# Second layer of a four-layer network as one block, with its next stage's loads begun early

**Trace summary.** One profiled execution on the slowest core, in us unless ns is written; L12 is line 12 of the kernel. 1 busy time (PEld: TensorE's weight loads), 2 busy tenths in 40 slices (PEclk: granted clock), 3 DMA queues, 4 the chain that ended last, 5 costly groups with the idle time before them and its releaser, 6 DMA issues. The chain is left out here.

```text
span 4273.5 us, 57459 instructions
## 1 busy us (share of the span) xinstructions
PE 3827.7 (90%) x19776; PEld 2677.7 (63%) x19776; DVE 2246.5 (53%) x4756; ACT 1604.6 (38%) x2985; POOL 789.9 (18%) x441
## 2 busy tenths in 40 slices
PE   7999589998999989879999899997969988748996
PEld 2333278887788867668888788876723333235663
DVE  5777255556555555355555555555356666322331
ACT  2777433322333222133222332223126666613342
POOL 2221121111211112121111211113122232220000
PEclk8999799999999999989999899998979999879998
DMA  6675321010111001120110210101065555246663
GB/s 193 193 206 161 109 58 45 22 44 26 44 45 40 27 28 50 45 89 28 39 44 6 65 44 23 44 5 63 26 192 148 164 157 146 73 147 152 155 162 88
DMA packets 258954, 362.84 MB, mean 85 GB/s; under 512 B 29216, under 2 KB 139200, under 8 KB 258256
## 3 DMA queue, kind: packets, MB, share of 16 engines
q1 hardware_dynamic: 239216, 341.96, 28.1%
q10 hardware_dynamic: 19584, 18.88, 1.3%
HBM read 255.59 MB, written 105.17 MB: 84 GB/s over the span
## 5 line engine op out<-in xcount | busy, mean ns | idle before, releaser
L1374 DVE TENSOR_REDUCE l_nmax<-l_R 128x2 f32<-128x1024 f32 x512 | 608.7, 1220 | 287.3 <-PE l_R L1167 285.6
L1883 ACT ACTIVATE l_probs<-l_S,l_nmax 128x257 f32<-128x257 f32 x512 | 244.4, 477 | 1064.4 <-DVE l_nmax L1990 1064.4
L1285 ACT ACTIVATE l_pT<-l_R 128x1024 f32<-128x1024 f32 x512 | 510.8, 1025 | 213.3 <-PE l_R L1178 208.7
L1990 DVE TENSOR_REDUCE l_nmax<-l_S 128x1 f32<-128x257 f32 x512 | 214.7, 419 | 244.6 <-PE l_S L1813 241.5
L1813 PE MATMUL l_S<-l_k,l_q 128*128 128x257 f32 x1024 | 305.7, 379 | 4.1 <-DVE l_q L1972 4.1
L1475 PE MATMUL l_G<-l_wv_hi,l_ctx_hi 128*128 128x256 f32 x1024 | 300.6, 294 | 0.0
L1167 PE MATMUL l_R<-l_ks,l_qs 48*128 48x512 f32 (+1 forms) x1024 | 236.4, 464 | 62.6 <-ACT l_pT L1285 23.6
L1476 PE MATMUL l_G<-l_wv_lo,l_ctx_hi 128*128 128x256 f32 x1024 | 284.1, 277 | 0.0
L1477 PE MATMUL l_G<-l_wv_hi,l_ctx_lo 128*128 128x256 f32 x1024 | 284.0, 277 | 0.0
L1929 POOL TENSOR_TENSOR l_wq_lo<-l_raw_wq,l_wq_hi 128x1024 fp32r<-128x1024 f32 x32 | 76.2, 2381 | 1045.3 <-ACT l_wq_hi L1869 1045.3
L1831 PE MATMUL l_V<-l_pT,l_v 128*128 128x256 f32 x1024 | 265.0, 381 | 3.3 <-DVE l_pT L2004 3.3
(11 more groups left out here) (208 smaller groups left out, 8240.1 us busy)
## 6 DMA issues: line engine op xcount, KB each, us to landing
l_parts<-l_hi SPq DMA_DIRECT2D x128, 256.0 KB, 3.2
l_qs<-l_parts SPq DMA_DIRECT2D x64, 384.0 KB
l_ks<-l_parts SPq DMA_DIRECT2D x64, 384.0 KB
l_parts<-l_lo SPq DMA_DIRECT2D x64, 256.0 KB, 5.8
l_o_rows<-l_oT SPq DMA_DIRECT2D x64, 256.0 KB, 8.1
l_raw_wk<-in_L_xattn_wk_dram SPq DMA_DIRECT2D x32, 512.0 KB
l_raw_wv<-in_L_xattn_wv_dram SPq DMA_DIRECT2D x32, 512.0 KB, 7.1
l_raw_wq<-in_L_xattn_wq_dram SPq DMA_DIRECT2D x32, 512.0 KB
```

The source lines that it names most:

```text
L1285: act.activation(pT[:, k % NP, :, :], ring[ring_at["E", n, u] % RING][:, :, :], ACT.Exp, scale=SCALE).then_inc(expd, 1)
L1374: dve.tensor_reduce(nmax[:, hp // 4, hp % 4, :, qt], ring[ring_at["S", n + 1, u] % RING][:, :, :], AX.X, ALU.max, negate=True)\
L1883: act.activation(probs[:, s % 4, :], S[s % 2][:, 0:KEYS], ACT.Exp, bias=nmax[:, s % 4:s % 4 + 1], accum_out=rsum[:, s % 4:s % 4 + 1]).then ...
L1990: dve.tensor_reduce(nmax[:, s % 4:s % 4 + 1], S[s % 2][:, 0:KEYS], AX.X, ALU.max, negate=True).then_inc(maxed, 1)
```

**Timings so far.**

| what | us |
|---|---|
| three runs: median (lowest to highest) | 4279.42 (4275.36 to 4283.13) |
| the profiled execution: time, span | 4275.28, 4273.5 |
| PE busy, share of the span, mean granted clock | 3827.7, 90%, 0.941 |
| DVE, ACT, POOL busy | 2246.5, 1604.6, 789.9 |
| first attention, start of a group's weight split on GpSimd, two groups in a row | 708.24, 769.89 |
| first transfer of the second layer, first DVE statistics of x | 509.83, 530.47 |
| last PE and last DVE work of the first attention begin | 1055.95, 1056.38 |
| table load for the root, and the root (ACT), as the second attention starts | 1.28, 0.30 |
| last DVE work of the first MLP begins; store of x of this half issued | 1797.49, 1798.21 |
| next half: first context transfer, load of x issued | 1807.83, 1816.99 |
| last MLP: store of x issued; first transfer of the third layer | 3095.35, 3103.65 |

**Reference program.**

```python
def _cross_attention(q_in, kv_in, wq, bq, wk, bk, wv, bv, wo, bo, bias_k, bias_v):
    qh = (q_in @ wq + bq).reshape(b, q_len, H, K)
    kh = (kv_in @ wk + bk).reshape(b, t, H, K)
    vh = (kv_in @ wv + bv).reshape(b, t, H, K)
    kh = jnp.concatenate([kh, broadcast(bias_k)], axis=1)
    vh = jnp.concatenate([vh, broadcast(bias_v)], axis=1)
    weights = jax.nn.softmax(einsum('bqhk,bthk->bhqt', qh, kh) / sqrt(K), axis=-1)
    return einsum('bhqt,bthk->bqhk', weights, vh).reshape(b, q_len, H * K) @ wo + bo

x = x + _cross_attention(_layer_norm(x, ln1), xf_1, ...)
x = x + _cross_attention(_layer_norm(x, ln2), xf_2, ...)
h = _layer_norm(x, ln_mlp)
return x + jax.nn.gelu(h @ w_fc1 + b_fc1, approximate=False) @ w_fc2 + b_fc2
```

**Patch.** The eight phases become one block. Buffers are allocated once and laid over each other: the MLP's weights lie in those of the attentions, the context's tokens in the queries and values, the GELU's output in the probabilities. Semaphores count on through the phases, so that every wait names a total. Each engine goes through its own sequence without a meeting, and a phase's first work waits for the buffers and data that it uses. The sequence of transfers is changed: the first weights of an attention or MLP are issued when the buffers come free in the phase before; the second half's context is loaded during the first MLP and turned between the last four products of that MLP; x is stored and loaded again in two pieces of four tiles. Keys of an attention's first group are projected ahead of the turning of x. At the very start the context's eight tiles are issued without waits, then constants and weights, and x last. The core of the diff:

```diff
-        def take_in(half):
-
-            with ExitStack() as c:
-                sem, sbp, psum = names(c)
-                tok = sbp("tok", [P, 4, DIM])
-                T = psum("T", [P, 2, KT, P])
...
+        raw_all = sb("raw", [P, 4, 1024])
+        w_all = sb("w", [P, 8, 1024], F32R)
+        q_all, v_all = sb("q", [P, 2, 1024]), sb("v", [P, 2, 1024])
+        k_all = sb("k", [P, 2, 2 * 2 * KEYS])
+        oT_all = sb("oT", [P, 4, 1024], F32R)
+        act1 = sb("act1", [P, 2, 4, DIM], F32R)
+        probs = sb("probs", [P, 4, KEYS])
...
+        raw1, raw2 = four(raw_all[:, 0:2, :]), four(raw_all[:, 2:4, :])
+        w1 = [four(w_all[:, 2 * x:2 * x + 2, :]) for x in range(2)]
+        w2 = [four(w_all[:, 4 + 2 * x:6 + 2 * x, :]) for x in range(2)]
+        act_out = [[four(oT_all[:, 2 * x:2 * x + 2, :]) for x in range(2)], [act1[:, x, :, :] for x in range(2)]]
+        ctok = [four(a[:, :, :])[:, i, :] for a in (q_all, v_all) for i in range(4)]
+        pT_two = [pT[:, i, :, :].rearrange("p c n -> p (c n)") for i in range(2)]
...
+        H, Y = [G[0], G[1], S[0], S[1]], [T[0], T[1], V[0], V[1]]
...
             def statistics(self, dve):
+                    if self.which == 0 and t % 4 == 0:
+                        dve.wait_ge(x_in[t // 4], 16 * (self.ni // 3 + 1))
+                    elif self.which:
+                        dve.wait_ge(o_added, 4 * STEPS * (2 * (self.ni // 3) + self.which) + min(t - 7, 0))
...
+            def load_ctx(half):
+                for t in range(TT):
+                    sp.dma_start(ctok[t], cx[half * TT + t]).then_inc(ctok_in[t], 16)
...
+                for n in "kvqo" if isinstance(g, int) else KINDS:
...
+                        wait(sp, w_lo[n], GROUPS * ph)
+                        wait(sp, w1_lo if n in "qk" else w2_lo, FG * (ph // 2))
...
+            def attention(ph):
+                wait(sp, out_put, GROUPS * ph)
+                wait(sp, in_put, GROUPS * ph)
+                sp.dma_start(cols[:, :, :], io[f"l1_cols{ph % 2}"]).then_inc(cols_in, 16)
+                weights(ph, 0)
+                NormX(3 * (ph // 2) + ph % 2).load(sp)
+                if ph == 0:
+                    for p in range(2):
+                        load_x(0, p)
+                with sp.Fori(1, GROUPS) as g:
+                    weights(ph, g)
+            def mlp(half):
+                def group(g):
+                    if isinstance(g, int) and g == 0:
+                        for n in "qk":
+                            sp.wait_ge(w_lo[n], GROUPS * 2 * (half + 1))
+                    gm(sp, w1_lo, half, g, 1, 0)
+                    sp.dma_start(raw1, w1_d[g]).then_inc(w1_in, 16)
+                    if isinstance(g, int) and g == 0:
+                        for n in "vo":
+                            sp.wait_ge(w_lo[n], GROUPS * 2 * (half + 1))
+                    gm(sp, w2_lo, half, g, 1, 0)
+                    sp.dma_start(raw2, w2_d[g]).then_inc(w2_in, 16)
+                group(0)
+                NormX(3 * half + 2).load(sp)
+                if half == 0:
+                    sp.wait_ge(scored, UN * STEPS * 2)
+                    sp.wait_ge(weighed, 4 * STEPS * 2)
+                    load_ctx(1)
+                with sp.Fori(1, FG) as g:
+                    group(g)
+            def hand_over(half):
+                for p in range(2):
+                    sp.wait_ge(added, FG * PER * half + (FG - 1) * PER + 4 * p + 4)
+                    sp.dma_start(tokens(x2, half, p), x_sb[:, 4 * p:4 * p + 4, :]).then_inc(stored[p], 16)
+                    if half == 0:
+                        sp.wait_ge(stored[p], 16)
+                        load_x(1, p)
+            sp.dma_start(ident[:, :], io["ident"]).then_inc(consts_in, 16)
+            load_ctx(0)
+            sp.dma_start(gam[:, :, :], io["l1_gam"]).then_inc(consts_in, 16)
+            sp.dma_start(bet[:, :, :], io["l1_bet"]).then_inc(consts_in, 16)
+            sp.dma_start(b1[:, :], io["l1_b1"]).then_inc(b1_in, 16)
+            attention(0)
+            attention(1)
+            mlp(0)
+            wait(sp, out_put, GROUPS * 2)
+            sp.dma_start(cols[:, :, :], io["l1_cols0"]).then_inc(cols_in, 16)
+            weights(2, 0)
+            hand_over(0)
+            NormX(3).load(sp)
+            with sp.Fori(1, GROUPS) as g:
+                weights(2, g)
+            attention(3)
+            mlp(1)
+            hand_over(1)
+            for p in range(2):
+                sp.wait_ge(stored[p], 32)
...
+            def take_in(half, t):
+                if half:
+                    pe.wait_ge(gelu, FG * PER)
+                pe.wait_ge(ctok_in[t], 16 * (half + 1))
...
+                def first(i):
                     if i >= 2:
+                        pw = FIRST[i - 2]
+                        put, per = PUT[pw[0]]
+                        pe.wait_ge(put, per * STEPS * ph + int(pw[1]) + 1)
+                    else:
+                        wait(pe, o_added, 4 * STEPS * ph - 1 + i)
+                    piece(0, FIRST[i], 0, i)
+                if ph == 2:
+                    pe.wait_ge(gelu, FG * PER)
+                pe.wait_ge(clo_put, TT * (ph // 2 + 1))
+                first(0)
+                first(1)
+                if ph == 2:
+                    pe.wait_ge(added, FG * PER)
+                wait(pe, unloaded, UN * STEPS * ph)
+                for t in range(2):
+                    norm.turn(pe, t)
+                first(2)
+                first(3)
...
+                                if half == 0 and isinstance(g, int) and g == FG - 1 and p == PAIRS:
+                                    take_in(1, 2 * t)
+                                    take_in(1, 2 * t + 1)
...
+            def w1_high(half, g):
+                act.wait_ge(w1_in, g * 16 + (16 + 16 * FG * half))
+                if isinstance(g, int) and g == 0:
+                    act.wait_ge(q_put, 2 * STEPS * 2 * (half + 1))
+                    act.wait_ge(k_put, 2 * STEPS * 2 * (half + 1))
+                gm(act, hidden, half, g, PER, 0)
+                act.activation(w1[0], raw1, ACT.Copy).then_inc(w1_hi, 1)
...
+                            if p == 1 and s == 3 and not more and ph % 2:
+                                w1_high(ph // 2, 0)
...
+                    if isinstance(g, int) and g == 0:
+                        w2_high(half, 0)
+                        norm.roots(act)
+                        for t in range(TT):
+                            norm.scale(act, t)
...
-        def phase(f, *args):
-
-            with nc.cleanup_on_exit():
-                f(*args)
-
-        for half in range(HALVES):
-            phase(take_in, half)
-            for a in range(2):
-                phase(attention, a)
-            phase(mlp, half)
...
         with nc.cleanup_on_exit():
             pair_layer(nc, io, "l0", io["x"], x1)
-        layer1(nc, io, x1, x2, ctx_stats)
+        with nc.cleanup_on_exit():
+            layer1(nc, io, x1, x2, ctx_stats)
         with nc.cleanup_on_exit():
```

More of the change, by code:

```diff
@@ L1466, in layer1 @@
     GROUPS = L1_HEADS // 2
+    STEPS = 2 * GROUPS
     GW = 2 * P
@@ new lines, in layer1 @@
+        n_bias_in, n_stat, n_var, n_root, n_inverted, n_normed, n_turned, n_scaled, n_hi, n_lo, n_biased = (
+            sem(f"norm_{n}") for n in ("bias_in", "stat", "var", "root", "inverted", "normed", "turned", "scaled", "hi", "lo", "biased"))
+        PROJ = [(0, "q0"), (1, "q1"), (2, "k0"), (3, "k1"), (4, "v0"), (5, "v1")]
+        FIRST = ["k0", "k1", "v0", "v1", "q0", "q1"]
+        OUT = [(5, "o0"), (6, "o1"), (6, "o2"), (7, "o3")]
+        LAST = STEPS - 1
+        PIECES = 10 * STEPS
@@ new lines, in number, with pieces, uses @@
+        def number(g, p):
+            return 2 * g + p if isinstance(g, int) else None
+        def pieces(g, p):
+            n = number(g, p)
+            out = [(s, what, p + 1) for s, what in PROJ] if n is None or n < LAST else []
+            return out + ([(s, what, p - 1) for s, what in OUT] if n is None or n > 0 else [])
+        def uses(ph, g, p, i, eng, s):
+            n = number(g, p)
+            start = 6 if n == 0 else 10 * LAST + 6 if n == LAST + 1 else None
+            if start is not None:
+                eng.wait_ge(s, PIECES * ph + start + i + 1)
+            else:
+                ge(eng, s, ph, g, p, 10, 2 + i + 1)
@@ new lines, in before, with run @@
+        def before(g, p, i):
+            own = pieces(g, p)
+            if i >= 2:
+                return own[i - 2][1:]
+            prev = pieces(g, p - 1)
+            return prev[i - 2][1:]
+        def run(eng, step):
+            for p in range(2):
+                step(0, p)
+            with eng.Fori(1, GROUPS - 1) as g:
+                for p in range(2):
+                    step(g, p)
+            for p in range(2):
+                step(GROUPS - 1, p)
+            step(GROUPS, 0)
@@ new lines, in run_mlp, with unit, units, there @@
+        def run_mlp(eng, group):
+            group(0)
```

(57 more changed lines are left out.)

1069 lines of the change are left out of this document (497 added, 572 removed).

**Estimate beforehand.** Stages were taken as bound by TensorE, phase meetings by its waits for weights or the layer norm's chain. Gains 16 + 24 + 26 + 1 + 3 = 70 us, taken to 66, gave 4213 us, range 4198 to 4236.

**After the run.** New time over old: 0.9844, so faster.

The changed kernel takes 4216.57 us (median of 4 runs, 4210.52 to 4224.47) against 4281.27 us (4 runs, 4275.36 to 4291.04) for the kernel before: a ratio of 0.9844, 95% interval 0.9829 to 0.9859. That is 64.7 us less, where 66 had been forecast. The profiled execution took 4220.62 us.

The account below looks back on a forecast made before the run.

Parts of the forecast that it names:

- TensorE waits for keys' weights, or for a root put behind the weight splits; both waits go: Where phases meet: keys' weights delayed the turning to 1073.29, the root behind the splits to 1607.02; both delays should end.
- Attention to attention: 8 us, twice: Between two attentions: with keys projected in the gap, the norm's chain sets the turning, at about 1065; 16 us saved.
- the 7.9 summed: Norm's chain between attentions: statistics 4.85, aggregation 0.6, table load and root 1.6, inverse and first tile 0.8 us.
- Attention to MLP: 12 us, twice: Into the MLP: weights split early, inverse at 1594 and turning at 1595 instead of 1607.02; 24 us saved.
- 4 us off for collisions: Whole kernel: sum of 70 us lowered to 66 because transfers and splits would collide with VectorE's chain.
- Between the halves: 26 us: First half's MLP to second half's attention: context turned early, half of x stored and loaded; turning at 1815.5, not 1841.46.
- Start 1 us, last store 3 us: Layer's ends: waits for x and constants eat most of the barrier's gain, leaving 1 us; halved last store gains 3.
- The change leaves the stages themselves alone: Inside the second layer's stages: bound by TensorE, one group each 61.65 us, not touched by the change.
- The other side of the forecast: Steady groups: new counters or strided GELU buffer add 2.5 us to 32 attention groups, 80 us, about 4290; slower, chance 0.03.

**Why the total was right and five of its terms were not.**

The main cause of the gain is that the weights of the next attention or MLP, and the next half's context, are loaded and split while the phase before still runs, so that at each meeting of phases only the layer norm's chain over x stands between the last sum and the first turning. With everything in one block but these loads held back until the last sum of the phase before, x handed over whole and the MLP's first split behind the attention, the kernel took 4269.8 us, where the changed one took 4216.57 and the kernel before 4281 to 4285; the second layer alone took 2590.1 us, against 2542.2 in the changed kernel and 2593.8 before. So beginning early is worth 48.0 us in the layer; in it the two pieces of x (9.0 us) and the cost of where the MLP's first split was put (9.2 us) about cancel. The block without it gained 20.9 us: 17.1 at the boundaries between phases and at the end, by cleanups and meetings that fell away and by small transfers that no longer stand ahead of the weights, and 3.8 at the start, where the first weights are asked for early in this kernel too. It lost 17.2 inside the attentions to another cause (below): 48.0 + 20.9 - 17.2 = 51.7, beside 51.6 measured.

Point by point:

- **TensorE waits for keys' weights, or for a root put behind the weight splits; both waits go:** right. The first turning of x came 7.4 and 7.2 us after the start of the last sum of the phase before, where it had come 16.9 and 21.2 us after. In the changed kernel the root waits for the statistics alone; held back, the loads put the weight splits ahead of it again into the MLP (the inverse waited 6.08 us for the root, 0.37 in the changed kernel).
- **Attention to attention: 8 us, twice:** 9.6 and 10.9, 20.5 in all instead of 16. The way from last sum to turning shrank by 9.5 us. The term that was mis-sized, the other way from the total, is the norm's chain from the start of the statistics to the turning: 6.8 us (1055.55 to 1062.36) instead of the 7.9 summed, since the table for the root, 1.28 us, was loaded ahead of the chain (at 1050.33) and only the root's 0.30 stands in it.
- **Attention to MLP: 12 us, twice:** the turning came 14.0 us closer to the last sum, but the stretch gained only 19.1 in all, both halves together, instead of 24. The step that failed is that the split of the MLP's first weights costs nothing where it was put. It stands in the attention's last step, where GpSimd's 4.54 us hold up VectorE: a scaling of 0.35 us took 2.99 and ended within 0.2 us of the split. TensorE waited 2.43 us for it and then ran at a granted clock of 0.56 for 3.5 us. With the split put behind the last step the way from the last attention split to the first of the last sums was 4.1 us shorter, the stretch gained 14.9 us a half instead of 9.6, and the layer took 9.2 us less (2542.2 to 2533.0), though the timed kernel did not get faster by it (4215.94). The Trainium skill, page "SBUF — State Buffer", section "Who interferes with whom", states such a lock between the two engines for the whole of an instruction, when VectorE works through two ports, and these rows agree. The prediction had taken 4 us off for collisions of that kind in the whole program; here they cost twice that.
- **Between the halves: 26 us:** 22.3. Turning of the second half's context came to lie in the MLP, and x went out and in by halves, as foreseen; from the end of the last sum it is 14.4 us to the turning, where 14.5 had been foreseen. The way up to the last sum grew by 2.7 us for the turnings laid between, where 3 had been foreseen. What no term had is the way behind the turning, from its start to the attention's next mark: 43.8 us before, 47.7 after, 3.9 us lost. GpSimd splits the queries' weights there (2.35 us) just as VectorE normalizes the first two tiles: 3.07 us, where it was 1.00. TensorE, 2.9 us without work before the turning, waits another 1.24 us in it, and its granted clock is 0.50 from 1798.9 to 1805.4 us, where before it was 1.00 in and behind the turning (1841.4 to 1845.6). With x handed over whole the stretch took 6.4 us more.
- **Start 1 us, last store 3 us:** 4.2 and 2.7. At the start TensorE did wait for the constants behind the context, as foreseen: its first turning came 9.8 us after the layer's first transfer instead of 4.3. But without a meeting the first attention's weights were asked for 6.3 us after it instead of 21.0, and GpSimd began to split them 4.0 us sooner (21.6 us after it instead of 25.6); the term for this was too small. With the later loads held back the start gained 3.8 us all the same. In one other trace of the same code the start took 2.7 us more, so its size is rough. With x stored whole the end took 2.6 us more, so halving the last store is what gained there.
- **The change leaves the stages themselves alone:** wrong, and the largest miss. The steady group of an attention went from 61.65 to 62.25 us, 17.2 us over the four attentions. The other side of the forecast had allowed for longer groups, but by counters and a strided buffer. The runs put it elsewhere: with nothing but the order of allocation put back, so that weights and attention outputs began at the bytes of before (117952 and 186976 instead of 118240 and 175616), the group took 61.72 us, the layer 17.3 us less and the kernel 4199.74. Inside the attentions 15.6 of the 17.2 us came back. TensorE had no gap in these groups and a granted clock of 1.00 in each of the traces. The same matmuls of the value projection took 277 ns before, 282 after and 278 with the old places. Why an address does that was not found: with both buffers on multiples of 64 bytes the group took 62.06.

So the layer gained 51.6 us where the terms said 66: the boundaries gave 68.8 of the 70 summed, by misses that cancel, and the longer attention groups took 17.2 back, nearly all of it by the addresses. The timed kernel gained 64.7. The other 13 us are not in the second layer's stretch: outside it the two traces differ by 3.1 us (1679.7 and 1676.6), the profiled execution of the kernel before was 6.0 us below the median of its runs, and that of the changed kernel 4.0 above. These are differences between executions of the same code, which outside the layer took between 1670.6 and 1684.2 us in the eight traces. That the forecast of 66 met the timed 64.7 so closely is luck, twice over: the misses at the boundaries cancel, and the spread between executions stands in for the loss inside the attentions. By the layer's own stretch the forecast was 14 us too high, and the missing term is the one of the addresses.

**What to carry to other kernels.**

Where phases meet, ask what stands between the last result and the first work that needs it, and move everything else ahead of it; of 68.8 us gained at the boundaries here 48 came from that, and 21 from the rest: the meetings that fell away, small transfers that no longer stand ahead, and the start. Put early work where the engines that share a port are free: a 4.5 us split on GpSimd inside a softmax's last step cost 4.1 us each time, part of it as a lower granted clock after TensorE had waited. And after buffers are laid out anew, compare one steady stage with the old one to a tenth of a microsecond before looking elsewhere, since a new place can cost as much as a boundary gives.

**What the runs showed of the hardware that had not been expected.**

- The length of a TensorE matmul depended on where the buffers lie in the state buffer: 277 against 282 ns, and 388 against 394 ns, for the same shapes, and 61.65 against 62.25 us for a group of a stage bound by that engine. Old places gave 61.72, weights and outputs both on multiples of 64 bytes 62.06; for the MLP's groups the same three layouts gave 44.80 us (changed), 44.39 and 44.18. Which buffer does it, and how, stays open.
- A wait cost more than its length. After 2.43 us of waiting in the attention's last step TensorE's granted clock was 0.56 for 3.5 us; without that wait it stayed at 1.00.
- VectorE's scaling of 256 columns went from 0.35 to 2.99 us beside a GpSimd instruction of 4.54 us. In the kernel before, VectorE's normalization of four tiles took 6.17 us beside the weight splits, and 1.91 in the changed one.
- What the one block saved with the next phase's loads held back differed by place: 0.5 and 1.0 us between two attentions, 4.6 and 4.4 between attention and MLP, 6.6 between the halves, with two cleanups in it. So it is no fixed price of a meeting; how much of it is the meeting and how much the changed order of small transfers behind it was not separated.
